# Twenty-two chunks of 2,500 edges in place of twenty-five of 2,125, in a graph network kernel

**Trace summary.** How to read it: one execution, slowest core, us unless ns; L and a number is a source line. 1 busy time by engine, 2 the same in 40 slices (tenths; PEclk the granted TensorE clock), 3 DMA queues, 4 the chain that set the end, 5 groups by cost and what they waited for, 6 DMA issues and landing times. The chain is left out here.

```text
span 3941.4 us, 130149 instructions
## 1 busy us (share of the span) xinstructions
PE 3504.6 (89%) x53732; PEld 3064.5 (78%) x53732; DVE 2594.9 (66%) x4650; ACT 1449.5 (37%) x1751; POOL 742.3 (19%) x502
## 2 busy tenths in 40 slices
PE   6657998799689989979989889979988998998997
PEld 5646998699679989968878768858867876886886
DVE  5647884465445554467657668858877876886886
ACT  1003221333233243344434235525534543553553
POOL 1754750372057047000000000000000000000000
PEclk9877997799589999979979879969988996996998
DMA  1234551465078656538736426616644662662664
GB/s 56 117 27 124 169 155 47 128 194 166 1 233 267 226 162 187 179 122 298 274 99 208 158 97 213 214 61 217 210 136 145 217 210 74 207 215 82 206 217 151
DMA packets 266779, 637.25 MB, mean 162 GB/s; under 512 B 60495, under 2 KB 96651, under 8 KB 266411
## 3 DMA queue, kind: packets, MB, share of 16 engines
q1 hardware_dynamic: 224200, 554.52, 42.6%
q10 hardware_dynamic: 23232, 66.49, 4.5%
q0 software_dynamic: 19200, 14.12, 1.9%
HBM read 557.52 MB, written 81.46 MB: 162 GB/s over the span
## 5 line engine op out<-in xcount | busy, mean ns | idle before, releaser
L792 ACT CAST dsthot<-hot 128x816 f32<-128x816 bf16 (+3 forms) x550 | 672.5, 1223 | 773.2 <-PE ps L2042 417.2
L801 PEld LDWEIGHTS ps<-parts,codes 125*128 125x128 bf16 x15000 | 624.1, 99 | 213.7 <-issue 150.5
L815 PE MATMUL ps<-dsthot,msg 128*64 128x136 f32 (+1 forms) x7500 | 701.7, 285 | 10.6 <-ACT dsthot L792 3.7
L801 PE MATMUL ps<-parts,codes 125*128 125x64 bf16 (+1 forms) x15000 | 693.6, 205 | 16.1 <-SPq L946 16.1
L815 PEld LDWEIGHTS ps<-dsthot,msg 128*64 128x64 f32 (+1 forms) x7500 | 598.8, 155 | 40.6 <-ACT dsthot L792 19.4
L996 DVE TENSOR_TENSOR msg<-ps,pay_on 128x768 f32<-128x768 f32 (+1 forms) x400 | 396.6, 991 | 304.5 <-PE ps L801 284.3
L875 POOL DMA_INDIRECT attr_slots<-attr_in,addr x425 | 539.7, 1270 | 154.1 <-issue 128.3
L801 PE MATMUL ps<-parts,hot 125*128 125x64 bf16 (+1 forms) x13125 | 473.9, 198 | 42.3 <-DVE hot L771 32.3
L801 PEld LDWEIGHTS ps<-parts,hot 125*128 125x128 bf16 x13125 | 454.0, 99 | 66.0 <-DVE hot L771 33.4
L2018 PEld LDWEIGHTS ps<-acc,parts 64*128 64x128 f32 x6250 | 391.3, 191 | 65.3 <-issue 65.3
L2018 PE MATMUL ps<-acc,parts 64*128 64x64 f32 x6250 | 425.9, 280 | 12.9 <-DVE parts L2067 12.6
(11 more groups left out here) (290 smaller groups left out, 3530.0 us busy)
## 6 DMA issues: line engine op xcount, KB each, us to landing
hot<-dst_hots SPq DMA_DIRECT2D x202, 442.0 KB, 4.9
codes<-src_hots SPq DMA_DIRECT2D x202, 416.0 KB, 3.3
hot<-dst_hots SPq DMA_DIRECT2D x202, 408.0 KB, 5.9
codes<-src_hots SPq DMA_DIRECT2D x202, 384.0 KB, 3.7
parts<-attr_turned SPq DMA_DIRECT2D x127, 448.0 KB, 3.8
codes<-rel_rows SPq DMA_DIRECT2D x50, 800.0 KB
pay<-pay_dram SPq DMA_DIRECT2D x277, 87.5 KB, 4.2
codes<-src_rows SPq DMA_DIRECT2D x25, 800.0 KB
```

Of the source, the lines that this page charges most:

```text
L792: return nc.scalar.copy(dsthot[:, s, 0:b1 - b0, :], dst16[q][:, b0 * WIN:b1 * WIN].rearrange("p (n w) -> p n w", w=WIN))
L801: m = nc.tensor.matmul(where(b - b0), hot_tile(r, b), table[:, b, k, r * width:(r + 1) * width], start=(r == 0 and k == 0), stop=(r == mas ...
L815: m = nc.tensor.matmul(o, lhs(b - b0), dsthot[:, s, b - b0, :], start=begin, stop=end)
```

**Old kernel.**

- median of three runs: 3,938.93 us (3,933.96 to 3,944.36)
- the profiled execution: 3,943.07 us, span 3,941.4 us
- TensorE busy / weight loads: 3,504.6 us (89%) / 3,064.5 us (78%)
- VectorE busy: 2,594.9 us (66%)
- ScalarE busy: 1,449.5 us (37%)
- GpSimd busy: 742.3 us (19%)
- granted TensorE clock, mean: 0.891 of full speed
- placing of 25 chunks: from about 118 to 251 us
- first sweep: about 335 to 637 us
- second sweep: about 745 to 1,002 us
- third, fourth sweep: about 1,106 to 1,366, 1,413 to 1,665 us
- spline sweeps: about 1,725 to 1,960, 2,020 to 2,228 us
- each gated sweep: about 265 us

**Reference program.**

```python
# block 0, two layers: a relation-typed message, then a GRU cell, then batch norm
t = jnp.einsum('nd,rde->rne', output, weight)
msg = t[rel_type, src] * norm[:, None]
swh = jax.ops.segment_sum(msg, dst, num_segments=N_NODES)
hstate = _gru_cell(swh, hstate, w_ih, w_hh, b_ih, b_hh)
...
# block 1, two layers: difference of two weighted graph convolutions
h = jax.nn.relu(_gcn(x, src, tgt, wp, W1p, b1p, n) - _gcn(x, src, tgt, wn, W1n, b1n, n))
...
# block 2, two layers: spline convolution
msg = (1.0 - uc) * h0[src] + uc * h1[src]
agg = jax.ops.segment_sum(msg, dst, num_segments=n_nodes)
...
# block 3, five layers: node MLP, edge MLP on 32 attributes, gated messages, layer norm
h = _leaky(x @ W1[l] + b1[l]) @ W2[l] + b2[l]
e = _leaky(edge_attr @ We1[l] + be1[l]) @ We2[l] + be2[l]
msg = h[src] * e * dot_scale[l]
agg = jax.ops.segment_sum(msg, dst, num_segments=n)
```

**Change tried.** The grid becomes 22 chunks of 20 columns (2,500 edges), the last one of 5 columns, padded. A column is now 125 consecutive edges of the list, one to a partition; before, a partition held 17 consecutive edges. The edge lists are loaded as 85 rows of 625 and turned by 5 transposes each instead of 17. The window becomes 152. The smallest and largest target of a chunk are now found after turning, by two reductions and a further pair of transposes. When the edges are placed, GpSimd's product over four fields is split into two fields on GpSimd and two on VectorE. The attributes of a chunk are loaded by a plain DMA from GpSimd's queue in which each partition reads 20 separate rows of 128 bytes, in place of an indirect DMA of 125 rows of 2,176 bytes; a column of attributes is put to its slots as before, 425 times in all. The first four sweeps put the attributes of chunks 0-7, 7-12, 12-17 and 17-22 (before 0-7, 7-13, 13-19, 19-25). The sweep's loop ends with one turn in place of two.

```diff
-CH, CT = 25, 17
+EC = E // TP
+CH, CT = 22, 20
 CE = TP * CT
+RR, RJ = 85, 5
...
-WIN = 136
+WIN = 152
...
-                    sp.dma_start(raw_i[:, k, :], a[name].rearrange("(c i) -> c i", c=CH)).then_inc(loads, 16)
+                    sp.dma_start(raw_i[:, k, :], a[name].rearrange("(r i) -> r i", r=RR)).then_inc(loads, 16)
...
-                    for t in range(CT):
-                        m = nc.tensor.transpose(ps[0:TP, k, t * CH:(t + 1) * CH], raw_f[k][:, :, t], ident[0:CH, 0:CH])
+                    for j in range(RJ):
+                        m = nc.tensor.transpose(ps[0:TP, k, j * RR:(j + 1) * RR], raw_f[k][:, j * TP:(j + 1) * TP],
+                                                ident[0:RR, 0:RR])
...
-        RANKS = chunks(CH, 4)
+        RANKS = chunks(CH, 3)
...
-                        nc.vector.tensor_tensor(pos_hot[:, c % 2], row_bc(left[:, c, :], SL),
+                        nc.vector.tensor_tensor(masked[c % 2][:, 2:4], tile_hot[:, c].unsqueeze(1).to_broadcast([TP, 2, CT, TB]),
+                                                edge[:, 2:4, c, :].unsqueeze(3).to_broadcast([TP, 2, CT, TB]),
+                                                op=ALU.mult)
+                        nc.vector.tensor_tensor(pos_hot[c % 2], row_bc(left[:, c, :], SL),
                                                 iota0[0:TP, 0:SL].unsqueeze(1).to_broadcast([TP, CT, SL]),
                                                 op=ALU.is_equal).then_inc(pos_ready, 1)
...
-                        shape = [TP, 4, CT, TB]
-                        nc.gpsimd.tensor_tensor(masked[c % 2], tile_hot[:, c].unsqueeze(1).to_broadcast(shape),
-                                                edge[:, 0:4, c, :].unsqueeze(3).to_broadcast(shape),
+                        shape = [TP, 2, CT, TB]
+                        nc.gpsimd.tensor_tensor(masked[c % 2][:, 0:2], tile_hot[:, c].unsqueeze(1).to_broadcast(shape),
+                                                edge[:, 0:2, c, :].unsqueeze(3).to_broadcast(shape),
                                                 op=ALU.mult).then_inc(masked_ready, 1)
...
         def put_attr(pool, c0, c1):
-            rows = a["edge_attr_32"].rearrange("(r t) k -> r (t k)", t=CT)
+            rows = a["edge_attr_32"].rearrange("(e p) k -> p e k", p=TP)
...
             def load(n):
-                nc.gpsimd.indirect_dma_start(
-                    out=attr_in[:, n % 2].rearrange("p t k -> p (t k)"), out_offset=None, in_=rows[:, :],
-                    in_offset=bass.IndirectOffsetOnAxis(ap=attr_row[:, c0 + n:c0 + n + 1], axis=0)).then_inc(attr_loaded[n % 2], 16)
+                c = c0 + n
+                nc.gpsimd.dma_start(attr_in[:, n % 2, 0:columns(c), :],
+                                    rows[:, c * CT:c * CT + columns(c), :]).then_inc(attr_loaded[n % 2], 16)
```

More of the change, by code:

```diff
@@ L113, in gnn_kernel @@
         iota0 = sb("iota0", [128, WIN])
-        attr_row = sb("attr_row", [TP, CH], I32)
         code_i = sb("code_i", [128, REL], I32)
         code_p = sb("code_p", [128, REL])
+        ends = sb("ends", [TP, 2, CH])
         first = sb("first", [CH, 2])
@@ L152, in gnn_kernel @@
         bnsc = sb("bnsc", [D, 4])
[L155 to L161, removed]
+        raw_i = over(parts[0:RR].bitcast(I32), 0, 3 * RJ * TP, "r (k i) -> r k i", k=3)
+        raw_f = [t[0:RR, 0:RJ * TP] for t in (wide, hid_t, dsthot[:].rearrange("p q n w -> p (q n w)"),
+                                              hot[:].bitcast(F32), h_t_all)]
+        edge_all = codes[0:TP].rearrange("p q r -> p (q r)").bitcast(F32)[:, 0:5 * CH * CT].rearrange(
+            "p (k e) -> p k e", k=5)
+        edge = edge_all.rearrange("p k (c t) -> p k c t", c=CH)
         small = [over(h_t_all[0:TP], k * CH * CT, CH * CT, "p (c t) -> p c t", c=CH) for k in range(7)]
@@ L165, in gnn_kernel @@
         tri = hid_t[:, 0:128].bitcast(BF16)
-        product = dsthot[0:TP].rearrange("p q n w -> p (q n w)")[:, 0:2 * 4 * CT * TB].rearrange(
-            "p (q c t b) -> p q c t b", q=2, c=4, t=CT)
-        pos_hot = hot[0:TP].bitcast(F32)[:, 0:2 * CT * SL].rearrange("p (q t s) -> p q t s", q=2, t=CT)
+        product = dsthot[0:TP].rearrange("p q n w -> p (q n w)")[:, 0:2 * 3 * CT * TB].rearrange(
+            "p (q c t b) -> p q c t b", q=2, c=3, t=CT)
+        pos_hot = [over(t[0:TP], 0, CT * SL, "p (t s) -> p t s", t=CT) for t in (
+            hot[:].bitcast(F32), dsthot[:].rearrange("p q n w -> p (q n w)"))]
         masked = [over(t[0:TP], 0, 4 * CT * TB, "p (f t b) -> p f t b", f=4, t=CT) for t in (acc01, acc2)]
@@ L171, in gnn_kernel @@
         signs = over(wide, 0, CH * 5 * TB, "p (c f b) -> p c f b", c=CH, f=5)
-        plain = over(acc01, 4 * CT * TB, CH * TB, "p (c b) -> p c b", c=CH)
-        kind = over(acc2, 4 * CT * TB, CH * TB, "p (c b) -> p c b", c=CH)
+        plain_all = over(acc01, 4 * CT * TB, 25 * TB, "p (c b) -> p c b", c=25)
+        kind_all = over(acc2, 4 * CT * TB, 25 * TB, "p (c b) -> p c b", c=25)
+        plain, kind = plain_all[:, 0:CH], kind_all[:, 0:CH]
         rows16 = msg[0:TP].rearrange("p q c -> p (q c)").bitcast(F16)[:, 0:2 * 5 * SL].rearrange(
@@ L300, in _ @@
                 for k, name in enumerate(("src", "dst", "edge_type_3")):
-                    sp.dma_start(raw_i[:, k, :], a[name].rearrange("(c i) -> c i", c=CH)).then_inc(loads, 16)
+                    sp.dma_start(raw_i[:, k, :], a[name].rearrange("(r i) -> r i", r=RR)).then_inc(loads, 16)
                 for k, v in ((3, a["edge_weight"]), (2, a["edge_weight1"].rearrange("e o -> (e o)"))):
-                    sp.dma_start(raw_f[k], v.rearrange("(c p t) -> c p t", c=CH, t=CT)).then_inc(loads, 16)
+                    sp.dma_start(raw_f[k], v.rearrange("(r i) -> r i", r=RR)).then_inc(loads, 16)
                 sp.wait_ge(loads, 16 * 5)
@@ L372, in layer_norm_relu, with edge_columns, turned_columns @@
             v.sem_inc(done, 1)
+        def edge_columns(k):
+            return edge_all[:, k, 0:EC].rearrange("p (r j) -> p j r", j=RJ)
+        def turned_columns(k):
+            return ps[0:TP, k, 0:EC].rearrange("p (j r) -> p j r", j=RJ)
         def load_late_constants(sp):
@@ L418, in _ @@
                 link = linked(v, dve_done)
[L420 to L425, removed]
+                nc.vector.tensor_copy(raw_f[1], raw_i[:, 1, :]).then_inc(raw_ready[1], 1)
+                nc.vector.tensor_copy(raw_f[0], raw_i[:, 0, :]).then_inc(raw_ready[0], 1)
+                link(nc.vector.memset(edge_all[:, :, EC:CH * CT], 0.0))
+                v.wait_ge(edges_turned, 1)
+                nc.vector.tensor_copy(edge_columns(1), turned_columns(1)).then_inc(edges_kept, 1)
+                v.wait_ge(edges_kept, 1)
+                for k, op in enumerate((ALU.min, ALU.max)):
+                    nc.vector.tensor_reduce(ends[:, k, 0:CH - 1], edge[:, 1, 0:CH - 1, :], AX, op)
+                    nc.vector.tensor_reduce(ends[:, k, CH - 1:CH], edge_all[:, 1, (CH - 1) * CT:EC], AX,
+                                            op).then_inc(ends_known, 1)
+                v.wait_ge(firsts_turned, 1)
+                nc.vector.tensor_reduce(first[:, 0:1], ps[0:CH, 5, 0:TP], AX, ALU.min).then_inc(ends_known, 1)
+                nc.vector.tensor_reduce(last[:], ps[0:CH, 5, 128:128 + TP], AX, ALU.max).then_inc(ends_known, 1)
+                v.wait_ge(ends_known, 4)
+                nc.vector.tensor_tensor(first[:, 1:2], last[:], first[:, 0:1], op=ALU.subtract).then_inc(ends_known, 1)
+                v.wait_ge(firsts_turned, 2)
+                nc.vector.tensor_copy(first_row[:], ps[0:1, 5, 256:256 + CH])
+                nc.vector.tensor_copy(win_f[:], ps[0:1, 5, 256:256 + CH])
+                nc.vector.tensor_copy(win_row[:], ps[0:1, 5, 256:256 + CH])
+                nc.vector.tensor_copy(span_row[:], ps[0:1, 5, 288:288 + CH]).then_inc(ends_known, 1)
+                v.wait_ge(ends_known, 6)
                 layer_norm_relu(v, link, x, h, h_ready)
@@ L431, in _ @@
                                              b_rz[D:D + 1, :].rearrange("p (g e) -> p g e", g=2), op=ALU.add))
[L432 to L440, removed]
+                v.wait_ge(firsts_spread, 1)
+                link(nc.vector.tensor_tensor(edge[:, 1], edge[:, 1], row_bc(ps[0:TP, 5, 320:320 + CH], CT),
+                                             op=ALU.subtract))
                 v.wait_ge(loads, 64)
@@ L481, in _ @@
                     turn_edges(k)
-                pe.wait_ge(raw_ready[1], 1)
-                turn_edges(1)
+                pe.wait_ge(ends_known, 2)
                 for k in range(2):
-                    t = nc.tensor.transpose(ps[0:1, 5, k * 128:k * 128 + CH], first[:, k:k + 1], ident[0:CH, 0:CH])
+                    t = nc.tensor.transpose(ps[0:CH, 5, 128 * k:128 * k + TP], ends[:, k, :], ident[0:TP, 0:TP])
                 t.then_inc(firsts_turned, 1)
-                pe.wait_ge(edges_kept, 9)
+                pe.wait_ge(ends_known, 5)
+                for k in range(2):
```

(61 more changed lines are left out.)

38 lines of the change are left out of this document (20 added, 18 removed).

**After the run.** New time over old: 0.942, so faster.

The kernel after takes 3,711.66 us (3,707.23 to 3,712.39, 4 runs) against 3,938.27 us before: a ratio of 0.942, 95% interval 0.941 to 0.944, or 227 us less. The profiled execution has a span of 3,709.1 us against 3,941.4 us, with a mean granted clock of 0.885 against 0.891: slightly lower, so it is not the clock that made the kernel faster. (With the experiments the kernel before is given by the median of its 13 runs, 3,937.56 us.)

A forecast was written before the change was run, and what follows sets the result against it. The prediction took TensorE as the limit in the eleven sweeps. It summed 260 us from the sweeps plus 25 from preparation minus 65 for the first sweep to 220 us less, giving 3,715 us, range 3,630 to 3,840.

The forecast's parts named there:

- The gain of the sweeps: Eleven sweeps: 340 us removed with three chunks each, less 80 us for the wider scatter, gives 260 us.
- that of the preparation: Before the sweeps: placing 15 to 20 us less, edge-list conversions some 10 less, ranking 6 longer; 25 us booked.
- the loss by GpSimd's attribute loads: First sweep: about 30 us lost to GpSimd's puts and loads, plus its 35 us share of the gain; 65 us.
- The main cause: Eleven sweeps, some 2,840 us with TensorE the limit: three chunks in 25 removed, 12% or 340 us.
- The wider window: Scatter in the sweeps: 152 columns for 136, about 10% more per record; at most 100 us, put at 80.
- The first sweep: GpSimd's 140 puts need 273 us plus seven loads, ending after 330 us; the sweep gains nothing, loses about 30.
- The 8 us: GpSimd's attribute loads in the first sweep: estimated issue per load of 2,500 pieces of 128 bytes.
- The way to the other side: Over 128 edges on one source tile, or spans over 152 targets, run all sweeps twice: about 6,400 us.

**Why the prediction was right.**

The forecast of 3,715 us (3,630 to 3,840) met the measured 3,711.66 us, and the way it named was the right one: fewer chunks in sweeps that TensorE bounds, less the wider window. That the number came so close is luck. The gain of the sweeps was put 22 us too high (260 against 238) and that of the preparation some 20 us too high; the loss by GpSimd's attribute loads was put 43 us too high (65 against 22).

**The main cause: three chunks fewer in each of eleven sweeps that TensorE bounds.** The prediction took 12% of the sweeps' time, 340 us, as gone in full. This is shown: the kernel after with 24 chunks of 2,250 edges in place of 22 of 2,500, all else kept, took 3,941.78 us, the time of before. Two chunks are 230 us, one is 115, three are 345 (two measured, the third taken to cost the same). 12% of the measured 2,764 us of the sweeps is 332; 345 is more, as the chunks are counted here at the wider window. What a chunk costs in a gated sweep hardly depends on the edges in it: 10.56, 10.55 and 10.50 us with 2,125, 2,250 and 2,500 edges at the same window of 152, as each tile is gathered and scattered as 128 slots whether they are filled or not.

**The wider window: right in kind, too small.** The prediction gave 100 us as the most and booked 80, supposing that weight loads would hide some of it. With the window of 152 alone put into the kernel before it took 107 us more (4,044.61 against 3,937.56 us). For 22 chunks that is 94 us, and records worked out from the profile give 102. A scatter record went from 69.1 to 75.9 ns in the gated sweeps and from 93.6 to 102.8 ns in the others. Even in the signed sweeps, where weight loads were busy for 99% of a window, nothing was hidden: with the window alone they grew by 16.2 and 16.5 us, their scatter by 16.4 and 16.6. What little was hidden lies in the spline sweeps, 4.7 us grown for 8.5 us of longer scatter each.

**The first sweep: the step that failed.** GpSimd puts the edge attributes in their slots during the first four sweeps, one column of 125 edges at a time. The prediction said that with 140 such puts and seven loads of 8 us each in the first sweep GpSimd would end after 330 us, so that this sweep "gains nothing and loses about 30 us". It gained 21 (291.8 to 271.0 us), and GpSimd needed 279 us. The 8 us was an estimate that no row showed; a load of 2,500 pieces took 3.05 us to issue. And the loads were counted twice: the 1.95 us a put, worked out from the kernel before, already held the loads between the puts; after the change it was 2.00 us. GpSimd's last put ended at 614.1 us against 611 for the last sum of the sweep. So GpSimd did outlast the sweep, as the prediction said, but held up the node work by 3 to 4 us only, and not the sweep: with loads in larger pieces the sweep was 269.5 us, 1.5 less. With the product of the placing stage back on GpSimd alone the sweep started 11 us later, the puts ended 11 us behind it, and the node work was held up by 6 us more.

The Trainium skill, in "DMA: Bandwidth & Descriptors", section "Anatomy of one DMA — SWDGE (gpsimd) path", says of descriptor generation that many descriptors can be emitted before their incremental cost shows. The traces agree only in part: from 125 to 2,500 pieces the issue rose from 0.59 to 3.05 us, about 1 ns a piece in the mean, and the first pieces cost more than the later ones, as the last load, of 625 pieces, already took 1.70 us. That is small for one load; 22 loads took some 54 us more of GpSimd's time.

**What the small pieces cost was looked for in the wrong place.** The loads do take time from the path, 22 us in all, as the kernel with the same bytes in larger pieces shows (3,689.64 us). But of that only 3 to 4 us lie in a GpSimd that outlasts the first sweep. The rest lies at the start of the second sweep, 6.6 us later to its first scatter, and inside the second and third, 2.5 and 8.3 us longer. There loads of other data came late: with the small pieces among their work the 16 DMA engines, busy all the time in both kernels, moved 146 GB/s in 6 us at the start of the second sweep in place of 374. In the third sweep TensorE stood still for 5.78 us behind a cast whose matrices had not landed. For the 5.5 us that it stood still in the second the profile names no releaser, and that cause stays open.

**Preparation: mis-sized.** Booked were 25 us (15 to 20 from placing, 10 from conversions, less 6 for ranking, which comes to 19 to 24). At the first scatter of the first sweep 3 us were left. Placing gave 9 us, as its cycle rose from 5.18 to 5.51 us instead of falling to 5. The prediction took GpSimd's product of 5.13 us for its work and VectorE for an engine with room beside it. But GpSimd's product takes 3.04 us where it comes first; the rest was waiting for VectorE's comparison. The two engines took turns before and after, and a cycle is the sum of what both do. GpSimd's first product of placing started 8 us later than before: the edge lists were turned 12 us sooner, but ranking began 1.5 us later and took longer. The product shared with VectorE is still worth having: with it back on GpSimd alone the kernel took 3,728.28 us, 17 more.

The sum by the runs: 107 for the window less 345 for three chunks is -238; small pieces +22 and the shared product -17 make -233 us; measured were -227. The 6 us left lie within what these single differences are uncertain by (the runs of the kernel with the product on GpSimd alone differ by 18 us, and the start of placing, 8 us later, is in none of the terms). The way to the other side, a second pass of all sweeps for a tile over 128 edges or a window over 152 targets, did not happen: there are eleven sweeps in the profile after.

**What to carry to other kernels.**

Where work runs over slots of fixed size, the number of rounds sets the time and not the fill: put as much into a round as the slots hold, and charge what has to widen for it. The charge was 107 us of window for 25 rounds at 115 us a round, so three rounds fewer paid three times over and one round fewer brought nothing (24 chunks took the time of 25). When a transfer's layout changes, count its pieces and look at the starts of stages, where nothing hides it; that an engine's queue has room in the middle of a stage says nothing of them. And when work moves to an engine with idle time, ask whether that idle time is free while the other engine runs: look for a record of each instruction with nothing beside it, and add those.

**What the runs showed of the hardware.**

While the edges are placed, VectorE and GpSimd did not run beside each other. In the kernel after GpSimd's product ran from 225.73 to 228.13 us; VectorE's, of the same size, is shown from 226.33 to 229.19 us, which leaves 1.06 us behind the end of the other. By VectorE's one-hot comparison (2,560 elements in 2.81 us, right after) 1,000 elements need 2.81 x 1000/2560 = 1.10 us. So 1.8 of its 2.86 us are waiting, though the profile counts them as busy, and the two halves ran one after the other.

GpSimd waits in the same way. The shortest records (durations min/median/max in ns) are those with nothing beside them, or those that came first. Of the kernel before:

```profile
L658 POOL TENSOR_TENSOR acc<-parts,codes x25: 3036/5220/5282, 115.8 to 241.3; 125x1700 f32<-125x1700 bf16 x25
L619 DVE TENSOR_TENSOR hot<-h_t,iota x25: 2425/3312/5257, 115.9 to 240.3; 125x2176 f32<-125x2176 f32 x25
```

of the kernel after:

```profile
L689 POOL TENSOR_TENSOR acc<-parts,codes x22: 1867/2399/2880, 123.8 to 242.3; 125x1000 f32<-125x1000 bf16 x22
L647 DVE TENSOR_TENSOR acc<-parts,codes x22: 1189/2858/2861, 124.1 to 242.9; 125x1000 f32<-125x1000 bf16 x22
```

and of the kernel after with the product on GpSimd alone:

```profile
L686 POOL TENSOR_TENSOR acc<-parts,codes x22: 3548/6127/6187, 122.8 to 252.5; 125x2000 f32<-125x2000 bf16 x22
L647 DVE TENSOR_TENSOR hot<-h_t,iota x11: 2825/3952/5964, 123.0 to 245.1; 125x2560 f32<-125x2560 f32 x11
```

The shortest records of a cycle add up to 3.04 + 2.42 = 5.46 us before, 1.87 + 1.19 + 2.81 = 5.87 us after, and 3.55 + 2.83 = 6.38 us with the product on GpSimd alone. The cycles took 5.18, 5.51 and 6.10 us, 0.3 to 0.4 us less than these sums in each. A cycle is thus the sum of both engines' work, and sharing won because VectorE needs 1.19 us for the 1,000 elements for which GpSimd needs 1.87.

The Trainium skill, in "SBUF — State Buffer", section "Who interferes with whom", says that a VectorE instruction with two inputs in SBUF contends with a GpSimd instruction that reads SBUF, and calls the ports that the two share an exclusive lock. The traces agree, with the 1.06 us above. By that rule "busy" on VectorE beside GpSimd is not a measure of its work, and an estimate for a product to be shared has to add both halves.

The issue of a plain DMA from GpSimd's queue took 0.59 us with 125 pieces, 1.70 with 625, 2.34 with 1,375, 2.84 with 2,250 and 3.05 with 2,500 (the last loads of the kernels with 22 and with 24 chunks have fewer columns).

A float32 scatter of 12% more columns took 10% longer, to the same 102.6 to 102.8 and 75.9 to 76.2 ns a record in three kernels.
